# Later batches' context products moved into the passes, three of eight masks on ScalarE, and a new order on every engine

## The chip, the cores and the metric
One core of one Trainium2 chip runs the whole kernel. The metric is the time of one execution on the device in microseconds (us), median of the runs. PE is TensorE, DVE is VectorE, ACT is ScalarE, POOL is GpSimd, SP is SyncE, which issues some of the transfers.

## What is computed
The input x is 4 x 512 x 128 (float32), the context 4 x 154 x 96. Four residual steps follow one another, each on the layer-normed x:

```
x = x + tanh(g_xattn[0]) * cross_attention_8_heads_of_64(LN(x), ctx) 
x = x + tanh(g_ffn[0])   * (attention over the 16 heads of one token, then 8 experts weighted by a softmax gate)(LN(x))
x = x + tanh(g_xattn[1]) * cross_attention_16_heads_of_8(LN(x), ctx, mask)
x = x + tanh(g_ffn[1])   * product_key_experts(LN(x))
```

The last step is the one with most work. For each token and each of 8 heads it forms 32 + 32 key scores, keeps the top 16 of each, then the top 16 of the 16 x 16 sums, and mixes the rows of two tables of experts with gelu and softmax weights.

## The kernel before
**Tiles and stages.** The 2048 tokens are 16 tiles of 128 (`TILES`), four per batch. Each tile passes four stages: *a* (first attention, unit 0: `u0_`), *b* (head attention and gate), *c* (second attention, units 1 and 2: `u1_`, `u2_`, eight heads of 8 each) and *d* (product keys). In a step's name the letter ahead of the underscore is the stage.

**Setup.** Ahead of the tiles stands a block that folds weights and, in a loop over the four batches (`products(b)`, lines 359 to 411), computes what depends on the context alone: keys (`k`), keys folded with the query weights (`G`, line 221), second-attention keys (`KB`, line 314), values folded with the output weights (`VW`, lines 397 and 326) and block-diagonal second-attention values (`v_blk`, transposed into `VC`, lines 320, 388 and 330). One buffer `cbuf` holds the context of one batch.

**Passes.** Then every engine runs the same list of calls 22 times (16 tiles and `DEPTH` 6), `body(i)`, each call with its own lag: `d_floor(i - 4)` handles tile i - 4 in pass i. The order is a written list per engine; an engine issues in that order and waits on semaphores (`wait`, `done`). Tiles `score_banks`, `bank7`, `bank3` and `bank4` of PSUM, and `prob_even`, `prob_odd` and `prob_t`, are shared between steps; `SHARED` says in what turn.

**The product-key steps.** With product keys, DVE finds top values (`d_top`, lines 1330 to 1334), the candidates' top 16 (`d_ctop`, lines 1366 to 1370), the normaliser (`d_zinv`) and scales one set of exponentials (`d_over`, line 1427, which releases the sums of that tile). It then writes the threshold `floor` (line 1414) and its negative `nfloor` (line 1418). POOL multiplies out the 32 x 32 grid of each head (`d_sums`, line 637, tile `sums`, 3 buffers). DVE masks it against the threshold (`d_mask`, line 1438, tile `wexp`, 4 buffers). PE turns and adds the eight masked grids in PSUM (`d_weights`, line 1049), DVE multiplies by gelu (`d_gw`, line 1448), and PE forms the output (line 1061). A routine for masks on ACT (`d_mask_act`: a Prelu, then a Relu) is written, but no pass calls it.

**The attentions.** PE writes scores, DVE takes the largest (line 1164), ACT the exponentials with their sums (line 715), eight calls per unit, each followed by a read of the accumulator. Unit 0 is normalised by POOL (`norm`, line 595). Units 1 and 2 are divided behind the values product (`unit_on`, line 1190) by reciprocals of ACT's sums. `c_res` (line 1201) adds stage c's result and stands behind a round trip PE, ACT, PE.

Of the kernel before, what the change touches and what calls it, by code (L numbers as in the profile page):

```python
# [6 lines left out]
BF16 = mybir.dt.bfloat16  # L7
# [5 lines left out]
P = 128  # L13
# [5 lines left out]
UNIT = 8  # L19
# [4 lines left out]
VN = UNIT * HD1  # L24
FH, FD = 16, 8
# [45 lines left out]

def flamingo_kernel(nc, d_x, d_ctx_t, d_mask, d_rows, d_cols, d_wk0, d_wqt0, d_wvt0, d_wout0, d_f_wq, d_f_wdt, d_f_wup, d_f_bd, d_f_wo, d_f_wg, d_f_we, d_wk1, d_wqt1, d_wv1, d_wo1, d_pk_wq, d_pk_keys, d_pk_down, d_pk_up, d_out):
    es = ExitStack()
    with es:
# [12 lines left out]
        VW = sb("VW", [P, BATCH, CHUNKS * D])  # L87
        VC = sb("VC", [P, BATCH, 2, CHUNKS * VN])
# [17 lines left out]
        up = sb("up", [P, GRID // P, D])  # L106

# [3 lines left out]


        with ExitStack() as tmp:
# [16 lines left out]
            wv1 = scratch("wv1", [CD, P])  # L130
# [32 lines left out]
            @block.sync  # L163
            def _(sp):

                sp.dma_start(f_wdt[:, :], d_f_wdt).then_inc(fold_in, 16)
                sp.dma_start(f_wup[:, :], d_f_wup).then_inc(fold_in, 16)
                sp.dma_start(f_bd[:, :], d_f_bd).then_inc(fold_in, 16)
                sp.dma_start(pk_wq[:, :, :], d_pk_wq).then_inc(fold_in, 16)
                sp.dma_start(pk_keys[:, :, :], d_pk_keys).then_inc(fold_in, 16)  # L170
                sp.dma_start(row_sb[:, :], d_rows).then_inc(small, 16)
                sp.dma_start(col_sb[:, :], d_cols).then_inc(small, 16)
                sp.dma_start(mask8[:, :, :], d_mask[0:1, :, :]).then_inc(small, 16)
                sp.dma_start(wqkv[:, 0:D], d_f_wq).then_inc(small, 16)
                sp.dma_start(wg[:, :], d_f_wg).then_inc(small, 16)

                sp.dma_start(cbuf[:, :], d_ctx_t[0, :, :]).then_inc(ctx_in, 16)
                for b in range(1, BATCH):

                    sp.wait_ge(BT.sem, BT.after("vw0", b - 1))  # L180
                    sp.dma_start(cbuf[:, :], d_ctx_t[bass.ds(b, 1), :, :].rearrange("a c m -> (a c) m"))\
                        .then_inc(ctx_in, 16)
                sp.wait_ge(xt_in, 32)
# [1398 lines left out]
```

## Time and profile before
| | us |
|---|---|
| median of 3 runs | 976.75 (970.99 to 977.0) |
| the profiled execution | 975.85 |
| its span, first to last instruction | 974.1 |
| setup, until the first tile's first step | 85.9 |
| DVE, PE, POOL, ACT busy | 744.1, 766.9, 539.3, 444.1 |

A pass is best measured from one tile's first `sums` to the next tile's. In rows of a timeline, "x3" merges three instructions of one kind, and the bracket tells how long the engine sat idle just ahead and what released it. Busy shares mix setup, fill, steady passes and drain, so the rows below are taken stage by stage.

### The profile page before, as it was taken

To read this page: it belongs to the slowest core of one execution; us is meant where nothing else is said; L and a number is where in the kernel's file an instruction comes from. 1 tells how busy PE (TensorE), PEld (TensorE's weight loads), DVE (VectorE), ACT (ScalarE), POOL (GpSimd) and SP (SyncE) were. 2 spreads that over 40 slices of the span, in tenths; PEclk is the share of its full clock that TensorE was granted. 3 is DMA by queue.
4 is the path that set the end of the run, shared out by engine and by line. 5 is a ranking of instruction groups with operands and counts; after the bars stand their busy time and mean duration, and the time that the engine had idled before them with its cause. 6 is when DMAs were issued, how large, how long until landed. Compare 5 with 4: busy or idle time off the path is not lost.

```text
span 974.1 us, 15362 instructions
## 1 busy us (share of the span) xinstructions
PE 766.9 (79%) x4446; PEld 607.2 (62%) x4446; DVE 744.1 (76%) x2760; ACT 444.1 (46%) x1479; POOL 539.3 (55%) x298
## 2 busy tenths in 40 slices
PE   5996557878888888888888888878888888786836
PEld 4884334546666666666666666757675757574735
DVE  2353133687979797979797979797988888888887
ACT  1122144546464646464646464646455555544311
POOL 0000332376675757585848484848484848482735
PEclk9998565859797979798989888898889888878868
DMA  7000000000000000000000000000000000000000
GB/s 213 7 14 0 1 0 1 1 1 1 1 4 1 4 1 4 1 4 1 4 1 4 1 4 1 4 1 4 1 4 1 3 1 4 1 3 1 4 1 5
DMA packets 5397, 7.68 MB, mean 8 GB/s; under 512 B 929, under 2 KB 4258, under 8 KB 5122
## 3 DMA queue, kind: packets, MB, share of 16 engines
q10 hardware_dynamic: 1584, 3.83, 1.3%
q1 hardware_dynamic: 3730, 2.87, 1.2%
q8 instruction: 36, 0.59, 0.3%
q14 instruction: 47, 0.39, 0.1%
HBM read 5.66 MB, written 1.05 MB: 7 GB/s over the span
## 4 chain that ended last, share of the span: by engine, by line
POOL 39%; issue 27%; DVE 14%; PE 8%; ACT 3%; POOLq 0%; DVEq 0%; ACTq 0%
POOL sums L637 22%; POOL prod L621 7%; POOL prob_even L595 4%; DVE cand L1368 2%; POOL rs_a L571 2%; DVE nmax L1164 2%; POOL rs_c L571 2%; DVE cbest L1370 1%; DVE cbest L1366 1%; DVE cand L1385 1%; DVE wexp L1438 1%; POOL rs_b L571 1%; PE ps L925 1%; PE ps L943 1%; PE ps L1049 1%
## 5 line engine op out<-in xcount | busy, mean ns | idle before, releaser
L637 POOL TENSOR_TENSOR sums<-sim 128x1024 f32<-128x1024 f32 x128 | 289.7, 2280 | 53.8 <-DVE floor L1414 33.4
L1438 DVE SCALAR_TENSOR_TENSOR wexp<-sums,floor 128x1024 f32<-128x1024 f32 x128 | 203.1, 1600 | 0.0
L1049 PE MATMUL ps<-ident,wexp 128*128 128x128 f32 x1024 | 152.4, 307 | 11.8 <-DVE wexp L1438 11.8
L1049 PEld LDWEIGHTS ps<-ident,wexp 128*128 128x128 f32 x1024 | 140.9, 162 | 31.1 <-issue 16.7
L728 ACT ACTIVATE prob_t<-ps 128x512 f32<-128x512 f32 x144 | 75.4, 524 | 147.0 <-PE ps L925 147.0
L608 POOL TENSOR_TENSOR prod<-qkv 128x1024 f32<-128x1024 f32 x32 | 74.5, 2348 | 68.9 <-DVE qkv L1208 68.9
L715 ACT ACTIVATE prob_even<-ps,nmax 128x154 f32<-128x154 f32 x256 | 95.3, 402 | 26.1 <-DVE nmax L1166 26.1
L943 PE MATMUL ps<-VC,prob_t 128*128 128x64 f32 (+1 forms) x640 | 95.9, 318 | 9.6 <-ACT prob_t L728 9.6
L943 PEld LDWEIGHTS ps<-VC,prob_t 128*128 128x128 f32 (+1 forms) x640 | 92.9, 232 | 13.9 <-ACT prob_t L728 13.9
L621 POOL TENSOR_TENSOR prod<-att,qkv 128x1024 f32<-128x1024 f32 x32 | 74.6, 2351 | 34.8 <-ACT att L755 34.8
L1164 DVE TENSOR_REDUCE nmax<-ps 128x6 f32<-128x924 f32 x48 | 53.4, 1113 | 29.3 <-PE ps L912 20.4
L925 PE MATMUL ps<-ident,prob_even 128*128 128x128 f32 x320 | 59.3, 306 | 14.0 <-POOL prob_even L595 7.3
L571 POOL TENSOR_TENSOR rs_a<-var_a,half 128x1 f32<-128x1 f32 x16 | 20.5, 1282 | 84.9 <-DVE var_a L1155 84.9
L571 POOL TENSOR_TENSOR rs_c<-var_c,half 128x1 f32<-128x1 f32 x16 | 15.6, 975 | 90.8 <-DVE var_c L1155 90.8
L1061 PE MATMUL ps<-up,gel 128*128 128x128 f32 x256 | 56.8, 412 | 9.9 <-DVE gel L1448 9.8
L925 PEld LDWEIGHTS ps<-ident,prob_even 128*128 128x128 f32 x320 | 40.7, 154 | 32.9 <-issue 15.6
L1061 PEld LDWEIGHTS ps<-up,gel 128*128 128x128 f32 x256 | 52.9, 316 | 11.8 <-DVE gel L1448 11.7
L1007 PE MATMUL ps<-we,av_t 128*128 128x512 f32 x64 | 37.2, 664 | 26.6 <-ACT y_g L807 18.1
L715 ACT ACTIVATION_READ_ACCUMULATOR prob_even<-ps,nmax 128x1 f32 x256 | 56.3, 220 | 0.0
L715 ACT ACTIVATE prob_odd<-ps,nmax 128x154 f32<-128x154 f32 x128 | 47.7, 399 | 10.2 <-DVE nmax L1166 10.2
L571 POOL TENSOR_TENSOR rs_b<-var_b,half 128x2 f32<-128x2 f32 x16 | 12.7, 796 | 66.6 <-DVE var_b L1151 66.6
L925 PE MATMUL ps<-ident,prob_odd 128*128 128x128 f32 (+1 forms) x160 | 29.6, 303 | 21.7 <-ACT prob_t L728 11.0
(207 smaller groups left out, 1585.3 us busy)
## 6 DMA issues: line engine op xcount, KB each, us to landing
xs<-in_x ACTq DMA_DIRECT2D x1, 1024.0 KB, 13.0
out_x<-xs SPq DMA_DIRECT2D x16, 64.0 KB, 1.5
cbuf<-in_ctx_t SPq DMA_DIRECT2D x4, 153.8 KB, 2.2
pk_wq<-in_pk_wq SPq DMA_DIRECT2D x1, 512.0 KB, 6.5
we<-in_f_we ACTq DMA_DIRECT2D x1, 512.0 KB, 9.0
down<-in_pk_down ACTq DMA_DIRECT2D x1, 512.0 KB, 10.4
up<-in_pk_up ACTq DMA_DIRECT2D x1, 512.0 KB, 11.4
row_sb<-in_rows SPq DMA_DIRECT2D x1, 326.0 KB
```

What stands on the lines that cost most here:

```text
L571: pool.tensor_tensor(out_[:, 0:n], in_[:, 0:n], half[:, 0:n], ALU.pow).then_inc(done(name), 1)
L608: pool.tensor_tensor(prod[:, k, :].rearrange("p (h g d) -> p h g d", g=FH, d=FD), q.unsqueeze(2).to_broadcast([P, n, FH, FD]), kk.unsqueez ...
L621: pool.tensor_tensor(prod[:, k, :].rearrange("p (h d g) -> p h d g", g=FH, d=FD), att[:, k * n:(k + 1) * n, :].unsqueeze(2).to_broadcast([ ...
L637: pool.tensor_tensor(sums[:, h % NSUM, :, :], sim[:, h, :].unsqueeze(2).to_broadcast([P, KEYS, KEYS]), sim[:, PH + h, :].unsqueeze(1).to_b ...
L715: ins = act.activation(prob[u][:, h * CTX:(h + 1) * CTX], ps[:, h // 3, (h % 3) * CTX:(h % 3 + 1) * CTX], ACT.Exp, bias=nmax[:, u, h:h + 1 ...
L728: act.activation(prob_t[:, 4 * r:4 * r + n, :], ps[:, BANK7, 0:n * P].rearrange("p (c n) -> p c n", n=P), ACT.Copy).then_inc(done(f"u{u}_a ...
L925: mm = pe.transpose(ps[0:n, BANK7, (c % 4) * P:(c % 4 + 1) * P], prob[u][:, c * P:c * P + n], ident[:, :])
L943: mm = pe.matmul(ps[:, BANK7, 0:VN], prob_t[0:n, c, :], VC[0:n, b, u - 1, c * VN:(c + 1) * VN], start=(c == 0), stop=(c == CHUNKS - 1))
L1049: mm = pe.matmul(ps[:, WBANK + c // 4, (c % 4) * P:(c % 4 + 1) * P], wexp[:, h % NEXP, c * P:(c + 1) * P], ident[:, :], is_transpose=True, ...
L1061: mm = pe.matmul(ps[:, BANK4, 0:D], gel[:, c, :], up[:, c, :], start=(c == 0), stop=(c == GRID // P - 1))
L1164: dve.tensor_reduce(nmax[:, u, 0:6], ps[:, 0:2, 0:3 * CTX].rearrange("p k (h m) -> p k h m", m=CTX), X_AXIS, ALU.max, negate=True)
L1438: dve.scalar_tensor_tensor(out=wexp[:, h % NEXP, :], in0=e, scalar=floor[:, h:h + 1], in1=e, op0=ALU.is_ge, op1=ALU.mult).then_inc(done(f" ...
```

## The change
1. The setup computes only batch 0's context products. For batches 1 to 3, 20 new steps (`x_`) do them inside the passes, at tiles 0, 4 and 8; `G` and `KB` keep room for four batches, `VW` and `VC` for two. SP loads `cbuf` in the passes. The setup's loads come in another order (context first), and a different split of PSUM banks is used.
2. Units 1 and 2 get their sums of exponentials from 8 columns of ones in `VC` (72 columns in place of 64); ACT's accumulator is no longer read there, and the reciprocal is taken in `unit_on` from PSUM. ACT signals after heads 3, 6 and 7, so that PE can begin turning earlier. Unit 0 stays as it was.
3. Masks 1, 4 and 7 of each tile are made on ACT (two instructions each), the other five on DVE. `sums` has 4 buffers, `wexp` 6.
4. Three small DVE instructions take another form: `mx` and `nfloor` by a reduction, `nb_b` as two single columns.
5. The list of calls of every engine, the lags, and the turns in `SHARED` are new.

```diff
-        NSUM, NEXP = 3, 4
+        NSUM, NEXP = 4, 6
...
-                for b in range(BATCH):   # setup, ACT, DVE and PE alike
...
+        def next_batch(t):
+            return 0 <= t < TILES - PER_BATCH and t % PER_BATCH == 0
+        def prepared(eng, name, t):
+            if t % PER_BATCH == 0:
+                wait(eng, name, t - PER_BATCH)
...
+            def ctx_w(g, t):
+                if not next_batch(t):
+                    return
+                pe.wait_ge(ctx_in, 32 + 16 * (t // PER_BATCH + 1))
+                vacated(pe, f"x_w{g}", t)
+                ctx_values(pe, g, BANK7).then_inc(done(f"x_w{g}"), 1)
...
                 for h in range(UNIT):
+                    if u == 0:
+                        ins = act.activation(x, y, ACT.Exp, bias=nmax[:, u, h:h + 1], accum_out=rsum[:, h:h + 1])
+                    else:
+                        ins = act.activation(x, y, ACT.Exp, bias=nmax[:, u, h:h + 1])
...
-                        mm = pe.matmul(ps[:, BANK7, 0:VN], prob_t[0:n, c, :], VC[0:n, b, u - 1, c * VN:(c + 1) * VN],
+                        mm = pe.matmul(ps[:, BANK7, 0:VZ], prob_t[0:n, c, :], VC[0:n, b % SLOTS, c, u - 1, :],
...
+                dve.reciprocal(rinv[:, u, :], ps[:, BANK7, VN:VZ]).then_inc(done(f"u{u}_rec"), 1)
...
-                dve.tensor_copy(mx[:, :].unsqueeze(2), best[:, :, 0:1]).then_inc(done("d_mx"), 1)
+                dve.tensor_reduce(mx[:, :], best[:, :, 0:1], X_AXIS, ALU.max).then_inc(done("d_mx"), 1)
...
-                dve.tensor_scalar(nfloor[:, :], floor[:, :], -1.0, None, ALU.mult).then_inc(done("d_nfl"), 1)
+                dve.tensor_reduce(nfloor[:, :], floor[:, :].unsqueeze(2), X_AXIS, ALU.max, negate=True).then_inc(done("d_nfl"), 1)
...
             def body(i):        # ACT
+                exps(2, i - 3)
+                d_mask_act(1, i - 4)
+                prob_out(2, 0, i - 3)
+                b_aexp(i - 2)
+                prob_out(2, 1, i - 3)
+                d_mask_act(4, i - 4)
+                prob_out(2, 2, i - 3)
+                b_resid(i - 2)
+                exps(0, i - 1)
+                oc_out(i - 3)
```

**ACT, the middle of a pass.** Unit 2's exponentials (8 calls), the copies of the turned probabilities, stage b's exponentials `att`, unit 0's exponentials. Before:

```order
L715 ACTIVATE prob_even,rsum<-ps,nmax 128x154 x8
L728 ACTIVATE prob_t<-ps 128x512
L755 ACTIVATE att<-att 128x256
L684 ACTIVATE xr_b<-xs,nb_b,rs_b 128x128
L728 ACTIVATE prob_t<-ps 128x512
L728 ACTIVATE prob_t<-ps 128x256
L715 ACTIVATE prob_even,rsum<-ps,nmax 128x154 x8
L746 ACT_TABLE_LOAD
```

Now:

```order
L739 ACTIVATE prob_even<-ps,nmax 128x154 x8
L853 ACTIVATE wexp<-sums,nfloor 128x1024
L856 ACTIVATE wexp<-wexp,floor 128x1024
L754 ACTIVATE prob_t<-ps 128x512
L781 ACTIVATE att<-att 128x256
L754 ACTIVATE prob_t<-ps 128x512
L853 ACTIVATE wexp<-sums,nfloor 128x1024
L856 ACTIVATE wexp<-wexp,floor 128x1024
L754 ACTIVATE prob_t<-ps 128x256
L703 ACTIVATE xr_b<-xs,nb_b,rs_b 128x128
L737 ACTIVATE prob_even,rsum<-ps,nmax 128x154 x8
L843 ACTIVATE av_ct<-ps 128x128
```

Two masks now stand ahead of the first and the last copy of unit 2's probabilities; no table load comes with them.

**DVE, from unit 2's division to the residual x2.** `rinv` and `av_c` are unit 2's reciprocal and division, `xs<-xs,ps` is `c_res`, `x` is x2. Before:

```order
L1190 TENSOR_TENSOR av_c<-ps,rinv 128x64
L1174 RECIPROCAL rinv<-rsum 128x8
L1268 TENSOR_TENSOR av<-av,arec 128x128
L1132 BN_AGGR mv_a<-stat_a 128x2
L1201 TENSOR_TENSOR xs<-xs,ps 128x128
```

Now:

```order
L1326 RECIPROCAL rinv<-ps 128x8
L1329 TENSOR_TENSOR av_c<-ps,rinv 128x64
L1368 TENSOR_REDUCE av<-prod 128x64
L1399 RECIPROCAL arec<-asum 128x16
L1340 TENSOR_TENSOR xs<-xs,ps 128x128
```

One large reduction now stands between unit 2's division and `c_res`.

**PE, scores of units 1 and 2 in a pass that prepares a batch.** `ps<-cw,cbuf` are the context's value products. Before:

```order
L910 MATMUL ps<-KB,q_t 128x308
L886 MATMUL ps<-ident,xn_b 128x128
L967 MATMUL ps<-wqkv,xt_b 128x384
L1049 MATMUL ps<-ident,wexp 128x128 x24
```

Now:

```order
L999 MATMUL ps<-KB,q_t 128x308
L167 MATMUL ps<-cw,cbuf 128x128 x7
L974 MATMUL ps<-ident,xn_b 128x128
L1141 MATMUL ps<-ident,wexp 128x128 x8
L1059 MATMUL ps<-wqkv,xt_b 128x384
```

The products stand ahead of stage b's turn, and the eight-instruction groups of `wexp` are spread out.

## Rows read from the trace of the kernel before

**Rows 1.** Windows over fill, one steady pass and drain; columns as its header says.

```profile
core 0: us, PE busy (x) PEld busy (x) DVE busy (x) ACT busy (x) POOL busy (x), PEclk, DMA share, GB/s
85.50:204.30 118.80, 74.49 (x292) 47.51 (x294) 48.60 (x213) 45.77 (x172) 37.33 (x26) 0.65 0.00 1
405.00:455.00 50.00, 42.18 (x250) 33.68 (x248) 43.29 (x169) 26.70 (x91) 33.64 (x19) 0.86 0.01 2
805.00:974.00 169.00, 122.42 (x732) 102.01 (x726) 140.81 (x463) 61.77 (x192) 96.97 (x47) 0.81 0.01 3
```

**Rows 2.** Timeline of POOL: start, length, instruction, idle ahead; first sums of six tiles.

```profile
204.29 1.91 POOL L637 TENSOR_TENSOR sums<-sim 128x1024 f32<-128x1024 f32 x1 [0.36 <-DVE floor L1414]
...
405.50 5.64 POOL L637 TENSOR_TENSOR sums<-sim 128x1024 f32<-128x1024 f32 x3 [0.36 <-DVE floor L1414]
412.44 2.88 POOL L637 TENSOR_TENSOR sums<-sim 128x1024 f32<-128x1024 f32 x1 [1.29 <-DVE wexp L1438]
...
455.53 1.91 POOL L637 TENSOR_TENSOR sums<-sim 128x1024 f32<-128x1024 f32 x1 [0.36 <-DVE floor L1414]
...
804.79 5.64 POOL L637 TENSOR_TENSOR sums<-sim 128x1024 f32<-128x1024 f32 x3 [0.36 <-DVE floor L1414]
...
943.03 20.88 POOL L637 TENSOR_TENSOR sums<-sim 128x1024 f32<-128x1024 f32 x8 [15.85 <-DVE floor L1414]
```

**Rows 3.** Timeline of DVE in the pass from 405 us.

```profile
405.53 1.90 DVE L1418 TENSOR_SCALAR nfloor<-floor 128x8 f32<-128x8 f32 x1
...
426.33 0.29 DVE L1201 TENSOR_TENSOR xs<-xs,ps 128x128 f32<-128x128 f32 x1 [1.59 <-PE ps L960]
...
432.33 0.17 DVE L1307 RECIPROCAL b_sc<-b_sc 128x1 f32<-128x1 f32 x1 [1.44 <-ACT gate L786]
...
441.71 1.27 DVE L1438 SCALAR_TENSOR_TENSOR wexp<-sums,floor 128x1024 f32<-128x1024 f32 x1
```

**Rows 4.** Groups by line and shape: count, busy us, mean ns, idle ahead.

```profile
L1438 DVE SCALAR_TENSOR_TENSOR wexp<-sums,floor 128x1024 f32<-128x1024 f32 x128 | 203.1, 1600 | 0.0
L1418 DVE TENSOR_SCALAR nfloor<-floor 128x8 f32<-128x8 f32 x16 | 30.4, 1903 | 0.6
L1299 DVE TENSOR_REDUCE b_sc<-gate 128x1 f32<-128x8 f32 x16 | 2.6, 161 | 0.5
L715 ACT ACTIVATION_READ_ACCUMULATOR prob_even<-ps,nmax 128x1 f32 x256 | 56.3, 220 | 0.0
```

**Rows 5.** Timeline of ACT, PE and DVE in the setup.

```profile
23.40 1.11 ACT L207 ACTIVATE cw<-ps,tg 96x1024 f32<-96x1024 f32 x1 [7.00 <-PE ps L349]
...
24.61 4.34 PE L367 MATMUL ps<-cbuf,wk 96*64 96x154 f32 x16 [1.31 <-DVE down L306]
...
43.88 2.31 PE L367 MATMUL ps<-cbuf,wk 96*64 96x154 f32 x16
...
47.74 3.96 PE L397 MATMUL ps<-cw,cbuf 96*128 96x128 f32 x34
...
49.57 2.72 DVE L320 TENSOR_TENSOR v_blk<-row_sb,blk 128x2464 f32<-128x2464 f32 x1 [0.46 <-ACT row_sb L219]
...
51.63 2.36 PE L406 MATMUL ps<-kt,wqt 64*128 64x154 f32 x16
...
53.92 1.31 PE L388 MATMUL ps<-ident,v_blk 128*128 128x128 f32 x10
...
57.45 2.31 PE L367 MATMUL ps<-cbuf,wk 96*64 96x154 f32 x16
```

**Rows 6.** Timeline of PE and DVE: first matmul, first step of a tile.

```profile
10.18 1.22 PE L340 MATMUL ps<-f_wup,f_wdt 64*128 64x256 f32 x2 [10.18 <-DMA pk_keys<-in_pk_keys]
...
85.94 0.29 DVE L1123 BATCH_NORM_STATS2 stat_a<-xs 128x6 f32<-128x128 f32 x1 [0.35 <-PEq L113]
```

**Rows 7.** Timeline of PE: the same output product in a steady pass and at the end.

```profile
411.25 3.75 PE L1061 MATMUL ps<-up,gel 128*128 128x128 f32 x16
...
969.80 2.05 PE L1061 MATMUL ps<-up,gel 128*128 128x128 f32 x16 [1.31 <-DVE gel L1448]
```

More of the change, by code:

```diff
@@ L108, in bank, with ctx_keys @@
+        far_row = sb("far_row", [1, BATCH, CTX], BF16)
+        mark_row = sb("mark_row", [1, ROWS_C], BF16)
         def bank(n, cols=BANK):
             return ps[:, n, 0:cols]
+        ctx_in = sem("ctx_in")
+        def ctx_keys(pe, bank_):
+            for h in range(UNIT):
+                mm = pe.matmul(ps[0:HD0, bank_ + h // 3, (h % 3) * CTX:(h % 3 + 1) * CTX], wk0[:, h * HD0:(h + 1) * HD0],
+                               cbuf[:, P:P + CTX], start=True, stop=True)
+            return mm
@@ new lines, in ctx_values @@
+        def ctx_values(pe, g, bank_):
+            for c in range(4 * g, min(4 * g + 4, CHUNKS)):
+                heads = [h for h in range(UNIT) if h * CTX < (c + 1) * P and (h + 1) * CTX > c * P]
+                for h in heads:
+                    off = P + c * P - h * CTX
+                    mm = pe.matmul(ps[:, bank_, (c % 4) * D:(c % 4 + 1) * D], cbuf[:, off:off + P], cw[:, h * D:(h + 1) * D],
+                                   start=(h == heads[0]), stop=(h == heads[-1]))
+            return mm
@@ L175, in _ @@
[L175 to L183, printed above, removed]
+                sp.dma_start(pk_wq[:, :, :], d_pk_wq).then_inc(keys_in, 16)
@@ L306, in _ @@
+                for b in range(SLOTS):
+                    ins = dve.tensor_copy(VC[:, b, :, :, VN:VZ],
+                                          heads_of[:, :, :].unsqueeze(2).to_broadcast([P, CHUNKS, 2, UNIT]))
+                ins.then_inc(V("ones"), 1)
+                dve.wait_ge(late, 16 * 3)
+                dve.tensor_scalar(we[:, :], we[:, :], g2, None, ALU.mult).then_inc(V("we"), 1)
                 dve.tensor_scalar(down[:, :], down[:, :], g3, None, ALU.mult).then_inc(V("down"), 1)
@@ new lines, in _ @@
+                pe.matmul(ps[:, 4, 0:P], wqt1[:, :], ident[:, :], start=True, stop=True).then_inc(T("wq1"), 1)
+                pe.wait_ge(V.sem, V.after("wk", 0))
+                ctx_small(pe, 0, 3).then_inc(T("kv"), 1)
+                pe.wait_ge(wt0, 16 * 3)
+                for h in range(UNIT):
+                    mm = pe.matmul(ps[0:CD, 5 + h // 4, (h % 4) * D:(h % 4 + 1) * D], wvt0[:, h, :], wout0[:, h, :],
+                                   start=True, stop=True)
+                mm.then_inc(T("cw"), 1)
@@ new lines, in _ @@
+                pe.wait_ge(A.sem, A.after("kt0", 0))
+                ctx_scores(pe).then_inc(T("g0"), 1)
+                pe.wait_ge(fold_in, 16 * 3)
+                pe.matmul(ps[:, 7, 0:2 * D], f_wdt[:, :], f_wup[:, :], start=True, stop=True)
+                pe.matmul(ps[:, 7, 2 * D:4 * D], f_bd[:, :], f_wup[:, :], start=True, stop=True).then_inc(T("wdu"), 1)
+                pe.wait_ge(A.sem, A.after("cw", 0))
+                pe.wait_ge(V.sem, V.after("wq1", 0))
+                for g, bank_ in enumerate([5, 6, 4]):
+                    mm = ctx_values(pe, g, bank_)
@@ L410, in _ @@
-                for b in range(BATCH):
-                    products(b)
+                pe.wait_ge(V.sem, V.after("v_blk", 0))
+                pe.wait_ge(A.sem, A.after("g0", 0))
+                for g in range(3):
+                    mm = ctx_turn(pe, g, g)
+                mm.then_inc(T("vc"), 1)
         xn = {s: sb(f"xn_{s}", [P, D]) for s in "abcd"}
```

718 lines of the change are left out of this document (398 added, 320 removed), and 25 rows, old and new, of tables (LINES, SHARED).

## Prediction

> **What bounds the kernel now.** I first read the windows, to split the span into stages. Setup lasts until 85.9 us [rows 6]. The fill, until the first tile's sums, lasts 118.4 us. Then come steady passes, and a drain of 169.3 us from the sums of tile 12 to the end [rows 2]. The reader should see that 12 passes take 804.79 - 204.29 = 600.5 us, 50.0 us each, and that the passes are regular.
>
> Second, the steady pass itself [rows 1]: DVE is busy 43.3 of 50 us, PE 42.2, POOL 33.6, ACT 26.7. Third, DVE's timeline, for what fills the other 6.7 us. No single wait does. Its largest are 1.59 us for `c_res` and 1.44 us for the gate's exponential [rows 3]; the rest are smaller waits of the same kind. So the pass is DVE's list of work, 43.3 us, plus about 6.7 us of round trips to PE, ACT and POOL. The chain of waits gives POOL the largest share, but POOL's sums are released by DVE's threshold each time [rows 2]: POOL is on the chain because DVE hands it over late, and it idles 16 us a pass.
>
> PE looks as full as DVE, but some of its 42.2 us is slow clock. The granted clock is 0.86 of full in that pass [rows 1], and the same 16 matmuls take 3.75 us in the pass and 2.05 us at the end [rows 7].
>
> **The change, part by part.** The sum is made against the profiled execution, 975.85 us, which is its span of 974.1 plus 1.75. It lies 0.9 us under the median.
>
> *Setup.* The three later batches repeat at 57.45 - 43.88 = 13.57 us [rows 5], so without them 3 x 13.57 = 40.7 us go, and the setup would end at 45.2. The new order loads the context first, and PE need not wait until 10.18 us for the folded keys' transfer [rows 6]; I take a start near 5. Against that, the folding of `wc` now ends the list, and three scalings of tables (about 0.7 us each) wait behind it. PE's work until then ran at half rate: 4.34 us for keys that later take 2.31 [rows 5]. If it stays slow, the setup ends at about 46; if it speeds up midway, at 34. I take 40: **-46 us** (-40 to -52).
>
> *DVE's list.* Three of eight masks leave, 3 x 1.60 = 4.8 us a tile [rows 4]. `nfloor` takes 1.90 us on 8 columns, on all 16 tiles alike, and the first sum on POOL, which starts at the same time, takes 1.91: it ends as that ends [rows 2, 3]. As a reduction of the same size it should take 0.16 [rows 4], which is -1.7 us. Splitting `nb_b` adds 0.2. The list falls from 43.3 to 36.6, and say 37.0 with the reciprocals now read from PSUM.
>
> The Trainium skill ("SBUF — State Buffer", Who interferes with whom) names the mechanism: a `tensor_scalar` in a two-port mode blocks against a POOL instruction, and a reduction never does. By that rule `nfloor` loses its wait wholly; without the rule, if the reduction waited as well, 1.7 us a pass would stay, some 26 us in all.
>
> *DVE's waits.* I walk the new list with the old lengths. `c_res` still waits for a round trip (PE turn, ACT copy, PE product); one reduction covers it, but the last copy of unit 2's probabilities now stands behind mask 4 on ACT, so some 1.5 us remain. x2 waits about 0.9, its square sum 0.5. The gate's logits follow directly, with nothing between to hide the POOL power: about 0.8. The gate's exponential costs 1.4 as before, the rest about 1.3. Together 6.4 us against 6.7. The pass becomes 37.0 + 6.4 = **43.4 us**, 6.6 less; over 12 passes -79 us. The bounds are 3.5 us of waits (the long ones covered) and 9.1 (PE behind, below).
>
> *ACT.* The 16 accumulator reads of units 1 and 2 go. They take 0.22 us each but partly overlap; I count -1.5 us a pass. Each mask on ACT is two instructions over 1024 columns. The nearest row is a scaled copy of 1024 columns, 1.11 us [rows 5]: 3 x 2 x 1.1 = +6.6. ACT goes from 26.7 to 31.8 of 43.4 us, beside other work; its cost is the delay of what stands behind it, counted above.
>
> *PE.* Eight more columns in 20 products are small beside a matmul that costs its issue: taken as nothing, since PE waits elsewhere in the pass. If that cover is gone, it is 20 x 2 passes of 8 columns, a few tenths of a microsecond.
>
> *POOL.* Same instructions, other order. Four `sums` buffers let the fourth start without the 1.29 us wait for mask 0 [rows 2]. This is off the path, so nothing.
>
> *Context in the passes.* Per batch, PE needs 3.9 us (keys and small products, 43.88 to 47.74), 4.0 (value products), 2.4 (scores) and 1.3 (one set of turns where there were two): 11.6 in all [rows 5]. DVE needs half of the 2.72 us of `v_blk` and 1.2 for `KB`, 2.6 together. Batch 1 falls into the fill, where PE is busy 74 of 119 us [rows 1]: +3. Batches 2 and 3 fall into steady passes, where neither DVE nor a warm PE has much room. I take half of PE's time, 6 us each: +12 together, so **+15**. Below, DVE's 2.6 alone give +5; above, all PE time gives +26.
>
> *Fill.* Its length is the latency of one tile through stages a, b and c to the threshold. The new lists keep three full passes between unit 0's maximum and that threshold, so I keep 118 (110 to 126).
>
> *Drain.* The passes of tiles 12 to 14 shrink as the steady one does, a little less each, 18 us together. The last tile's eight sums take 20.88 us for 8 [rows 2]; with three masks off DVE they meet fewer of them: -2. **-20**.
>
> Sum: 974.1 - 46 - 79 - 20 + 15 = 844, plus 1.75: about **845 us**, a seventh less.
>
> **The rivals.** A microsecond of pass counts 12 times in the steady part and about 3.4 times in the drain, so 15.4 us.
>
> *PE becomes the bound (0.20).* In a pass of 43.4 us, PE's present 42.2 us [rows 1] leave it almost no room. It fits only if its slow stretches get fast. For: the fast rate of [rows 7] and a denser pass. Against: PE still waits for ACT and DVE many times, and the clock falls after such gaps. If half of its present idle 7.8 us stays on unchanged busy time, the pass is 46.1: 845 + 2.7 x 15.4 = 887.
>
> *The new order also covers the waits (0.15).* With 3.5 us of waits the pass is 40.5: 845 - 45 = 800. For: most waits are round trips that one instruction in between would hide. Against: the gate's two steps still stand bare.
>
> *The pass keeps its 50 us (0.04).* DVE's savings turn into waits at the same round trips: 845 + 102 = 947.
>
> *Each of the five DVE masks waits out a whole sum on POOL (0.03).* Masks now average 1.60 against 1.27 undisturbed [rows 3, 4], so one in six of a sum's length is lost. Were it 1.91 each, five masks would cost 15.9 where I count 8.0: pass 51.3, 845 + 122 = 967. The skill's same section says the later of the two fully blocks, which would give this if every mask met a sum; the rows bear it out only in part.
>
> *Slower: ACT's order sets the pass (0.03).* Mask 4 waits on ACT for the fifth sum, and behind it stand unit 2's last copy and unit 0's exponentials, for which PE and then DVE wait. If DVE's savings are all lost there and the three masks' 6.6 us lie on the path, the pass is 56.6: 845 + 203 = 1048. It decides from a pass of 51.9 us on, since 845 + 8.5 x 15.4 = 976. Against it speaks ACT's 23 us of idle time in a pass [rows 1].
>
> My own case has 0.55, with a range of its own from 818 to 868.
>
> **How the numbers follow.** The predicted time is the likeliest case, 845. The range reaches just past the centres of the two nearest rivals, 798 to 890, and leaves out half of each, and the rest: about 0.2. What this kernel's measurement can tell from no change is about 1%. Only the last rival is slower; the fourth ends 1% below the time before, so its upper edge gives the 0.01 of no change: faster 0.96, same 0.01, slower 0.03.
>
> **What would show it.** The first tile's step at 34 to 46 us; the first sums 110 to 126 us behind it; `nfloor` at 0.2 us; DVE busy near 37 us in a pass and idle 6; first sums of successive tiles 43 us apart, longer by some 3 to 6 us where a batch is prepared; ACT's masks at 1.1 us an instruction; PE busy below 40 us a pass. It would be wrong first in the waits: if the pass lies far from 43, the busy time of DVE will be as said and its idle time not.

## The result: 923.9 us, and the profile after

| | us |
|---|---|
| before, median of 4 runs made beside the changed kernel (970.99 to 977.0) | 976.1 |
| changed, median of 4 runs (921.91 to 925.98) | 923.9 |
| ratio, 95% interval | 0.948 [0.944, 0.952] |
| the profiled execution of the changed kernel, its span | 921.91, 920.2 |

Faster by 5.2%, where I had forecast 845 us (798 to 890): the direction was right, the size far off. The windows of the changed kernel, over the fill, two steady passes without context and the drain; they answer to [rows 1].

```profile
core 0: us, PE busy (x) PEld busy (x) DVE busy (x) ACT busy (x) POOL busy (x), PEclk, DMA share, GB/s
42.50:161.70 119.20, 80.58 (x327) 54.46 (x328) 48.36 (x215) 42.67 (x143) 33.73 (x24) 0.70 0.01 2
657.92:703.64 45.72, 36.09 (x251) 28.22 (x251) 38.14 (x166) 31.85 (x81) 33.34 (x20) 1.00 0.01 3
703.64:750.37 46.73, 38.98 (x251) 30.15 (x251) 38.16 (x163) 31.89 (x81) 32.84 (x19) 0.93 0.01 3
750.37:920.20 169.83, 117.82 (x759) 96.84 (x759) 120.09 (x458) 88.35 (x187) 99.35 (x50) 0.86 0.01 3
```

DVE works 38.1 us in both passes. The second is 1 us longer, and the granted clock is 0.93 in it instead of 1.00. POOL's first sums of tiles 0, 1, 12 and 15, answering to [rows 2]:

```profile
161.70 3.78 POOL L656 TENSOR_TENSOR sums<-sim 128x1024 f32<-128x1024 f32 x2
...
217.93 3.78 POOL L656 TENSOR_TENSOR sums<-sim 128x1024 f32<-128x1024 f32 x2
...
750.37 1.91 POOL L656 TENSOR_TENSOR sums<-sim 128x1024 f32<-128x1024 f32 x1
...
890.84 18.92 POOL L656 TENSOR_TENSOR sums<-sim 128x1024 f32<-128x1024 f32 x8 [14.59 <-DVE floor L1553]
```

The twelve passes up to tile 12 take 750.37 - 161.70 = 588.7 us, where they took 600.5. The first tile's first step and the small instructions, from DVE's timeline, answer to [rows 6] and [rows 3]:

```profile
42.54 0.29 DVE L1259 BATCH_NORM_STATS2 stat_a<-xs 128x6 f32<-128x128 f32 x1
...
659.89 0.16 DVE L1557 TENSOR_REDUCE nfloor<-floor 128x8 f32<-128x8 f32 x1
...
669.50 0.21 DVE L1326 RECIPROCAL rinv<-ps 128x8 f32<-128x8 f32 x1 [0.94 <-PE ps L1035]
...
671.25 2.93 DVE L1577 SCALAR_TENSOR_TENSOR wexp<-sums,floor 128x1024 f32<-128x1024 f32 x1
...
679.70 1.22 DVE L1368 TENSOR_REDUCE av<-prod 128x64 f32<-128x1024 f32 x1 [0.74 <-POOL prod L640]
...
681.00 0.23 DVE L1340 TENSOR_TENSOR xs<-xs,ps 128x128 f32<-128x128 f32 x1
...
686.12 0.23 DVE L1435 SCALAR_TENSOR_TENSOR gate<-ps,b_sc,bg 128x8 f32<-128x8 f32 x1 [1.17 <-POOL b_sc L590]
...
687.10 0.16 DVE L1446 RECIPROCAL b_sc<-b_sc 128x1 f32<-128x1 f32 x1 [0.55 <-ACT gate L812]
...
688.69 1.40 DVE L1469 MAX8 best<-sim 128x8 f32<-128x32 f32 x14 [1.18 <-ACT sim L763]
```

And the groups that answer to [rows 4], with POOL's products beside them:

```profile
L1577 DVE SCALAR_TENSOR_TENSOR wexp<-sums,floor 128x1024 f32<-128x1024 f32 x80 | 132.9, 1665 | 1.7 <-POOL sums L656 1.7
L640 POOL TENSOR_TENSOR prod<-att,qkv 128x1024 f32<-128x1024 f32 x32 | 92.7, 2917 | 25.7 <-ACT att L781 25.7
L853 ACT ACTIVATE wexp<-sums,nfloor 128x1024 f32<-128x1024 f32 x48 | 55.7, 1161 | 22.0 <-POOL sums L656 22.0
L856 ACT ACTIVATE wexp<-wexp,floor 128x1024 f32<-128x1024 f32 x48 | 55.2, 1149 | 1.6
```

`nfloor` takes 0.16 us and ACT's masks 1.15 an instruction, as predicted. DVE's masks still average 1.67 us against 1.27 undisturbed.

Stage by stage:

| stage | before | predicted | after | predicted minus after |
|---|---|---|---|---|
| until the first tile's step | 85.9 | 40 | 42.5 | -2.5 |
| fill | 118.4 | 121.4 | 119.2 | +2.2 |
| 12 passes | 600.5 | 520.8 + 12 = 532.8 | 588.7 | -55.9 |
| drain | 169.3 | 149.3 | 169.8 | -20.5 |

So nearly all of the miss of 77 us (845.2 for the profiled execution's 921.9) lies in the passes and in the drain.

### The profile page after: what moved, and what is told of

Same layout as the page of the kernel before. It is cut to its first block, busy times and chain, and to the rows that moved or that the text cites. A ratio compares the mean times of both kernels' runs of the same rounds, so it can differ in the third digit from the quotient of the medians.

```text
span 920.2 us, 15190 instructions
## 1 busy us (share of the span) xinstructions
PE 722.2 (78%) x4406; PEld 566.0 (62%) x4406; DVE 642.0 (70%) x2713; ACT 532.3 (58%) x1340; POOL 530.2 (58%) x298
## 4 chain that ended last, share of the span: by engine, by line
POOL 48%; issue 31%; PE 8%; DVE 6%; ACT 2%; POOLq 0%; DVEq 0%; ACTq 0%
POOL sums L656 22%; POOL prod L627 9%; POOL prod L640 8%; POOL prob_even L614 3%; POOL rs_d L590 2%; DVE wexp L1577 1%; PE ps L1016 1%; PE ps L1001 1%; POOL rs_b L590 1%; POOL b_sc L590 1%; PE ps L1032 1%; POOL rs_a L590 1%; ACT prob_even L737 1%; PE ps L1188 1%; PE ps L1141 1%
## 5 line engine op out<-in xcount | busy, mean ns | idle before, releaser
L656 POOL TENSOR_TENSOR sums<-sim 128x1024 f32<-128x1024 f32 x128 | 254.3, 2004 | 26.0 <-DVE floor L1553 14.6
L1577 DVE SCALAR_TENSOR_TENSOR wexp<-sums,floor 128x1024 f32<-128x1024 f32 x80 | 132.9, 1665 | 1.7 <-POOL sums L656 1.7
L640 POOL TENSOR_TENSOR prod<-att,qkv 128x1024 f32<-128x1024 f32 x32 | 92.7, 2917 | 25.7 <-ACT att L781 25.7
L1035 PE MATMUL ps<-VC,prob_t 128*128 128x72 f32 (+1 forms) x640 | 81.8, 286 | 10.6 <-ACT prob_t L754 10.3
L853 ACT ACTIVATE wexp<-sums,nfloor 128x1024 f32<-128x1024 f32 x48 | 55.7, 1161 | 22.0 <-POOL sums L656 22.0
L856 ACT ACTIVATE wexp<-wexp,floor 128x1024 f32<-128x1024 f32 x48 | 55.2, 1149 | 1.6
L737 ACT ACTIVATE prob_even<-ps,nmax 128x154 f32<-128x154 f32 x128 | 47.7, 399 | 8.5 <-DVE nmax L1303 7.9
L590 POOL TENSOR_TENSOR rs_d<-var_d,half 128x1 f32<-128x1 f32 x16 | 24.6, 1538 | 38.8 <-DVE var_d L1290 38.8
L1016 PE MATMUL ps<-ident,prob_odd 128*128 128x128 f32 (+1 forms) x160 | 31.1, 316 | 16.1 <-ACT xt_a L713 6.4
L1368 DVE TENSOR_REDUCE av<-prod 128x64 f32<-128x1024 f32 x32 | 38.7, 1211 | 6.9 <-POOL prod L640 6.9
L1358 DVE TENSOR_REDUCE att<-prod 128x128 f32<-128x1024 f32 x32 | 38.2, 1212 | 6.3 <-POOL prod L627 6.3
```

The source lines that it names most:

```text
L590: pool.tensor_tensor(out_[:, 0:n], in_[:, 0:n], half[:, 0:n], ALU.pow).then_inc(done(name), 1)
L640: pool.tensor_tensor(prod[:, k, :].rearrange("p (h d g) -> p h d g", g=FH, d=FD), att[:, k * n:(k + 1) * n, :].unsqueeze(2).to_broadcast([ ...
L656: pool.tensor_tensor(sums[:, h % NSUM, :, :], sim[:, h, :].unsqueeze(2).to_broadcast([P, KEYS, KEYS]), sim[:, PH + h, :].unsqueeze(1).to_b ...
L737: ins = act.activation(x, y, ACT.Exp, bias=nmax[:, u, h:h + 1], accum_out=rsum[:, h:h + 1])
L853: act.activation(wexp[:, h % NEXP, :], e, ACT.Prelu, bias=nfloor[:, h:h + 1], alpha=STEEP)\
L856: act.activation(wexp[:, h % NEXP, :], wexp[:, h % NEXP, :], ACT.Relu, bias=floor[:, h:h + 1])\
```

## The experiments

Passes are measured from one tile's first sums to the next tile's, as before.

### Without the context in the passes
```diff
         def next_batch(t):
-            return 0 <= t < TILES - PER_BATCH and t % PER_BATCH == 0
+            return False
...
         def batch_of(t):
-            return t // PER_BATCH
+            return 0
```


> The change without any context product inside the passes: all 16 tiles use batch 0's products (the other batches' products are left out). Theory A (in-pass products cost what the long passes of the changed kernel's trace show, 56.2 - 46 in the first pass and 3.9+1.5+3.7+4.6 and 4.1+1.5+3.7+2.3 in the next eight): 35 us less than the changed kernel, about 889; all passes 46. Theory B (the prediction's price, half of PE's time hidden): 15 us less, about 909.

Measured: 900.9 us (895.1 to 905.5), ratio 0.924 [0.919, 0.928]. The kernel is 23 us faster, between the two expectations; in the profiled executions 6.7 us until the first sums (at 154.96) and 15.8 in the passes. Not all of it need be the context's, since the first sums move by 5 us between kernels with the same fill (below), and the clock differs too. The passes that remain are not equal, although every one has the same work:

```profile
254.38:301.09 46.71, 38.97 (x251) 30.15 (x251) 38.19 (x166) 31.90 (x81) 33.34 (x19) 0.93 0.01 2
301.09:351.85 50.76, 43.19 (x245) 34.71 (x245) 40.62 (x166) 31.89 (x81) 33.43 (x20) 0.81 0.01 2
```

Same columns as the windows above. The longer pass has the lower granted clock (0.81): a first sign that the clock counts.

### The three small instructions in their old forms, and in the kernel before in their new
```diff
# old forms in the changed kernel (mx and nb_b likewise); "before_forms" is the reverse edit in the kernel before
-                dve.tensor_reduce(nfloor[:, :], floor[:, :].unsqueeze(2), X_AXIS, ALU.max, negate=True)
+                dve.tensor_scalar(nfloor[:, :], floor[:, :], -1.0, None, ALU.mult)
```


> The change with the old forms of nfloor, mx and nb_b. Theory B (DVE's list sets the pass, as predicted): nfloor takes 1.9 again, +1.7 us a pass, 15.4 passes' worth, about 950. Theory A (a loop sets the pass that runs through POOL's list from rs_b to the normalisation, then PE and DVE back to rs_b; DVE idles 8.6 us in a pass, and what it does early in a pass is hidden): 0 to 8 us more, 924 to 932.

> The kernel before, with only the three small instructions in their new forms (mx and nfloor as reductions, nb_b as two columns). Theory B (DVE's list of work sets the pass, in the old order too): nfloor falls from 1.90 to 0.16 us, 1.7 us a pass; 15.4 x 1.7 = 26 us less: about 950 us. Rival (in the old order the 1.9 us of nfloor hid inside DVE's waits; its gain of 26 us in the changed kernel is one of the new order alone): 970 to 976 us.

Measured: old forms 949.9 us, 0.974 [0.972, 0.977], 26 us slower, as Theory B said. New forms in the kernel before: 976.5 us, 1.001 [0.998, 1.003]: no gain at all. DVE's timeline tells why; first the kernel before, then the same with new forms:

```profile
755.10 1.90 DVE L1418 TENSOR_SCALAR nfloor<-floor 128x8 f32<-128x8 f32 x1
...
760.66 1.27 DVE L1438 SCALAR_TENSOR_TENSOR wexp<-sums,floor 128x1024 f32<-128x1024 f32 x1
```

```profile
752.93 0.16 DVE L1419 TENSOR_REDUCE nfloor<-floor 128x8 f32<-128x8 f32 x1
...
756.94 2.69 DVE L1439 SCALAR_TENSOR_TENSOR wexp<-sums,floor 128x1024 f32<-128x1024 f32 x1
```

The first mask stands 5.56 us behind `nfloor`'s start before and 4.01 us with the new form. POOL's three sums end at 5.64. Now the mask meets the last of them, and waits for its end: 1.42 of the 1.74 us are given back in the next instruction of the same kind, as busy time. That is one pass. Over the whole run all masks together grew from 203.1 to 215.3 us, 12 of the 28 us that `nfloor` gave up on 16 tiles; in the twelve passes DVE's busy time fell by 7.7 us (518.7 to 511.0) and their length by 0.5. So part of the gain came back as blocked masks, and the rest became idle time at later waits.

### Masks without a second operand (no blocking between DVE and POOL)
```diff
-                dve.scalar_tensor_tensor(out=wexp[...], in0=e, scalar=floor[:, h:h + 1], in1=e, ...)
+                dve.tensor_reduce(wexp[:, h % NEXP, :], e.unsqueeze(2), X_AXIS, ALU.max)
```


> The change with the five DVE masks a tile replaced by a reduction over one element, which reads one SBUF operand (the mask itself is left out on these five). If DVE masks and POOL's products block one another: masks fall from 1.67 to about 1.2 us, POOL's two products from 2.92 and 2.77 to 2.35, the pass by 2 to 3 us, about 885. If the long masks and products are their own length: masks stay near 1.6, nothing moves, 924.

Measured: 901.8 us (900.9 to 904.9), 0.926 [0.923, 0.929]: 22 us. Masks take 1.21 us, POOL's products 2.35 (2.92 and 2.77 in the changed kernel), and passes without context 44.9 at a granted clock of 1.00, 0.8 us less than the changed kernel's 45.7 at the same clock. Some 15.4 x 0.8 = 12 of the 22 us are thus the blocking; the rest was not taken apart.

### POOL's normalisation of unit 0 made small
```diff
-                pool.tensor_tensor(pr, pr, rinv..., ALU.mult)
+                pool.tensor_tensor(pr[:, :, 0:1], pr[:, :, 0:1], rinv..., ALU.mult)
```


> The change with POOL's normalisation of unit 0 shrunk from 1232 to 8 columns (the rest of the normalisation is left out): POOL's list is 1.9 us shorter, DVE's is unchanged. Theory A (POOL is on the loop): 1.9 x 15.4 = 29 us less, about 895. Theory B (DVE's list and its waits set the pass, POOL is off the path): within 5 us of 924.

Measured: 924.2 us (918.3 to 931.5), 0.948 [0.942, 0.955]. No change within some 7 us, where Theory A had 29: that product, at the end of POOL's row, is off the path.

### All masks back on DVE, and mask 7 alone
```diff
-                d_mask_act(1, i - 4)          # ACT; 4 and 7 likewise
...
                 d_mask(6, i - 5)              # DVE; 1 behind 0 and 4 behind 3 likewise
+                d_mask(7, i - 5)
```


> The changed kernel with masks 1, 4 and 7 back on DVE, directly behind masks 0, 3 and 6. Theory B (DVE's list sets the pass): 3 x 1.67 = 5.0 us more on DVE; 5.0 x 15.4 = 77 us more: about 1001 us, pass 51. Rival 1 (ACT, 6.9 us lighter, gives back half in shorter waits): about 962. Rival 2 (the move of the masks bought nothing, the clock of PE sets the pass): 924.

> The changed kernel with mask 7 alone back on DVE, directly behind mask 6. Theory B (DVE's list sets the pass): 1.28 to 1.67 us more a pass, 20 to 26 us: 944 to 950 us. Rival 1 (DVE's idle time there takes it up, since ACT's exponentials come 2.3 us earlier without the mask): 924 us. Rival 2 (an instruction on DVE costs more than its length, as for the three masks together: 8 us a pass for 5): 1.6 x that, about 960 us.

Measured: three masks 1047.6 us, 1.074 [1.071, 1.078], 124 us more than the changed kernel, where I had 77 at most. Passes are 58 us: DVE's busy time rose by the 5.0 us expected (38.1 to 43.1), and its idle time from 7.6 to 14.9. One mask: 944.8 us (938.8 to 950.2), 0.969 [0.963, 0.975], 21 us, as Theory B said. So mask 7 costs about its length, and by subtraction masks 1 and 4 at those places cost twice theirs. Part of that may be the clock, granted at 0.76 in these passes; no run separates the two. PE's and then DVE's timeline with all three on DVE:

```profile
754.83 1.38 PE L1185 MATMUL ps<-up,gel 128*128 128x128 f32 x10 [1.88 <-DVE gel L1584]
```

```profile
761.65 0.21 DVE L1323 RECIPROCAL rinv<-ps 128x8 f32<-128x8 f32 x1 [3.21 <-PE ps L1032]
768.32 1.12 DVE L1298 TENSOR_REDUCE nmax<-ps 128x6 f32<-128x924 f32 x1 [3.56 <-PE ps L998]
```

PE stands behind `gel`, which mask 1 delays, and DVE then idles for unit 1's values and unit 0's scores, which stand behind that on PE. With the masks at these places on DVE, the new order is 7% slower than the kernel before: it pays only together with the masks on ACT.

### ACT's masks behind unit 2's last copy, always and in the last passes only
```diff
                 exps(2, i - 3)
-                d_mask_act(1, i - 4)
                 prob_out(2, 0, i - 3)
                 b_aexp(i - 2)
                 prob_out(2, 1, i - 3)
-                d_mask_act(4, i - 4)
                 prob_out(2, 2, i - 3)
+                d_mask_act(1, i - 4)
+                d_mask_act(4, i - 4)
                 b_resid(i - 2)
# "drain": the same for i >= 17 alone; on POOL, for i >= 18, d_sums(6) ahead of rsqrt_var("d")
```


> The changed kernel with ACT's masks 1 and 4 moved behind unit 2's third copy. Theory C (in the drain a pass is the latency of one tile from unit 1's maximum to its sums, and the two masks, 4.6 us, lie on it between unit 2's exponentials and its values): steady passes as they are, the drain passes of tiles 13 and 14 down from 47 to about 43: some 10 us less, 914. Rival 1 (other waits of the drain end last): 924. Rival 2 (in steady passes POOL's sums and PE's groups of wexp come later by the delayed masks): pass +1 us, 935 to 940.

> The changed kernel with another order in its last passes alone (from the one that has tile 14 in unit 2 on): on ACT masks 1 and 4 behind unit 2's third copy, and on POOL sum 6 ahead of rs_d in the very last ones. There unit 0 has no tile left, so that nothing of unit 0 stands behind the masks. Theory C' (in the drain a pass is one tile's latency, with 4.6 us of ACT's masks on it, and sim of the last tile waits 2.4 us for POOL's late sums): steady passes unchanged, the time from the first sums of tile 12 to the end 169.8 - 6 = 164 us; about 917 us. Rival (other waits end last): drain 169 to 170, about 924 us.

Measured: always, 989.8 us, 1.015 [1.011, 1.019], 66 us slower, worse than any expectation. Passes are 51 us. PE's and then DVE's timeline in one of them:

```profile
789.99 0.77 PE L1052 MATMUL ps<-wo,av_ct 128*128 128x128 f32 x2 [3.54 <-ACT av_ct L843]
```

```profile
790.79 0.29 DVE L1340 TENSOR_TENSOR xs<-xs,ps 128x128 f32<-128x128 f32 x1 [2.67 <-PE ps L1052]
```

Between unit 2's copies the masks fill time in which ACT waits for PE anyway. Behind them they push unit 0's exponentials and `av_ct`, and `c_res` waits 2.67 us where it waited for nothing. In the last passes only, where unit 0 has no tile left: 914.5 us (913.2 to 921.1), 0.940 [0.936, 0.943], and from tile 12's sums to the end it is 165.4 us for 169.8. The gain lies in the pass of tile 14; in the pass of tile 13, where ACT's masks were moved too, there is none (46.9 us for 46.8). The other 5 us came ahead of the first sums (at 156.6 us), where nothing was changed. That pass in the changed kernel and then in the edited one:

```profile
842.92:890.84 47.92, 32.13 (x194) 26.23 (x192) 27.88 (x132) 20.53 (x38) 17.69 (x10) 0.75 0.01 2
```

```profile
839.71:882.52 42.81, 29.64 (x193) 25.35 (x192) 27.02 (x132) 20.65 (x38) 17.59 (x9) 0.82 0.01 2
```

No engine is busy more than 32 of 48 us there: the pass is one tile's latency. The edit moves two things in it, and the traces take them apart. Of the 5.1 us, 1.6 are there before unit 2's exponentials, ahead of anything that was moved in this pass. Another 1.9 lie between these and unit 2's last copy, where ACT's two masks had stood (4.6 us long, in part in ACT's waits for PE). 0.5 lie behind it, and 1.1 at the copy of `sim`, which waited for POOL's late sums. ACT in the changed kernel and then in the edited one:

```profile
876.34 0.60 ACT L763 ACTIVATE sim<-ps 128x512 f32<-128x512 f32 x1 [2.37 <-POOL sums L656]
```

```profile
868.02 0.60 ACT L766 ACTIVATE sim<-ps 128x512 f32<-128x512 f32 x1 [1.30 <-PE ps L1127]
```

### Extra matmuls where PE waits
```diff
+            def fill(n, t):
+                for _k in range(n):
+                    pe.matmul(ps[:, WBANK, 0:P], zero[:, :], ident[:, :], is_transpose=True, start=False, stop=False, ...)
...
+                fill(8, i - 5)
                 turn("c", i - 3)
```


> The changed kernel with 25 extra matmuls a pass, which add zeros to the banks of the masked grids, ahead of five places where PE waits (8 ahead of stage c's turn, 6 of stage b's, 3 of unit 1's first turn, 6 of unit 2's values, 2 of wo's product); about 3.3 us of PE a pass at 0.13 us each. Theory D (the stretches of half clock lengthen the passes: those without context take 45.7 us at a granted clock of 1.00, 46.7 at 0.93, 50.8 at 0.81): granted clock 0.95 or more everywhere, the 12 passes together 10 to 20 us shorter: about 908 us. Rival (the low clock only follows from waits that other engines set; the extra matmuls delay what stands behind them): 924 to 950 us, with passes no shorter where the clock is full.

> The changed kernel with the extra matmuls of the kernel with 25 of them a pass, and the other order of the last passes: both together. If their gains (13 and 9 us) are independent: 902 us. If a shorter drain only moves the stretches of half clock: about 908.

> As the one with both, and 8 more extra matmuls a pass, ahead of stage b's turn of av (3), of x2 (3) and of the gate's logits (2), where the half clock still begins in every second pass. Theory D: those passes fall from 46.7 to 45.7 us, about 895 us. Rival (the matmuls stand in the chain of stage b and delay it by about 0.13 us each): pass +0.5 to +1, 905 to 915 us.

Measured: 25 extra matmuls 910.6 us (909.8 to 912.2), 0.934 [0.931, 0.937]; with the drain's order 906.4, 0.929 [0.926, 0.931]; with 8 more 903.4 us (900.8 to 903.65), 0.926 [0.923, 0.928], the fastest of the versions that leave nothing out. It is 20 us below the changed kernel, though PE does more. The profiled executions (899.1 and 920.2 us of span) take it apart: 2.6 us ahead of the first sums, 11.5 in the twelve passes, 7.0 in the drain, of which 4.4 came with the drain's order alone. With only 25 extra matmuls the twelve passes gained 3.9 us and not the 10 to 20 expected, since every second pass without context still took 46.7 us at a clock of 0.93. The 8 more took that away, as Theory D said (45.7), though the total fell between the two expectations (895 and 905). Two passes without context and three of those that prepare a batch in that version:

```profile
599.11:644.84 45.73, 39.64 (x285) 31.80 (x286) 38.09 (x166) 31.85 (x81) 33.34 (x19) 1.00 0.01 3
644.84:690.59 45.75, 39.66 (x285) 31.81 (x286) 38.10 (x166) 31.85 (x81) 33.36 (x19) 1.00 0.01 3
261.81:309.96 48.15, 41.91 (x301) 33.83 (x302) 36.83 (x166) 33.11 (x83) 32.53 (x20) 1.00 0.01 3
309.96:358.16 48.20, 43.51 (x314) 35.39 (x315) 40.39 (x169) 33.48 (x84) 34.22 (x20) 1.00 0.00 1
358.16:407.35 49.19, 42.92 (x318) 35.29 (x317) 36.80 (x166) 33.94 (x86) 32.51 (x20) 1.00 0.03 8
```

In these passes PE is at the upper level (2.4 GHz, granted clock 1.00), and every pass without context takes 45.7 us. So what the changed kernel's passes take above this (46.7 without context, 50.0 for 48.15 with it) is the clock's, and the 45.7 is not. Here the context costs 2.4 + 2.5 + 3.5 us, and 0.5 in the next pass, 8.9 a batch.

### A mask moved into DVE's idle place
```diff
                 b_mean_square(i - 3)
+                d_mask(6, i - 5)
                 b_logits(i - 3)
...
-                d_mask(6, i - 5)
```


> The changed kernel with mask 6 on DVE moved up from the middle of the top values to the place between the square sum of stage b and the gate's logits, where DVE idles 1.48 us. Theory A (a pass is DVE's list plus its open waits): the mask covers that wait but for 0.4 us, pass 0.8 us shorter, 15.4 x 0.8 = 12 us: about 912 us. Rival (the mask waits there for its sum on POOL, which stands behind rs_d, and pushes the gate and all behind it): 924 to 940 us.

Measured: 929.9 us (927.0 to 932.2), 0.954 [0.951, 0.957]: 6 us slower, the rival. A pass takes 46.39 us at a clock of 0.98 where it took 45.72 at 1.00. The mask waits for its sum on POOL, and the logits come 0.69 us later in the pass (28.89 for 28.20 us behind the first sums); at the mask's old place DVE now idles 0.8 us for ACT's exponential of `best`. The idle time was moved, not filled.

### One short sum on POOL, and mask 3 free of POOL
```diff
# POOL: all of sums set to zero once, at the start; d_sums
+            pool.memset(sums[:, :, :, :], 0.0)
...
+                n = 1 if h == 3 else KEYS
# DVE, d_mask
+                if h == 3: ins = dve.tensor_reduce(wexp[...], e.unsqueeze(2), X_AXIS, ALU.max)
```


> The changed kernel with sum 3 of each tile computed over 1 of its 32 rows (the buffers of the sums are zeroed once at the start; this part of the output is left out). POOL has 1.9 us less to do ahead of the attention products. Theory E (POOL's row of two sums, two products, three sums, two products is on the path, since DVE waits for the products): pass 0.7 to 1.9 us shorter, 895 to 913 us. Rival (POOL is off the path, as I predicted; its norm was): 924 us.

> The kernel with the short sum 3, and besides mask 3 as a reduction over single elements, which copies its sum and does not compare (this too is left out of the output). Theory F (the short sum made the kernel slower because POOL's second attention product then fell on mask 3, which waited for its end, 2.65 us where it took 1.62, just ahead of unit 2's division): mask 3 at 1.21 us, passes without context back to 45.7 or below, 905 to 924 us. Rival (the loss lies elsewhere, in the clock or in the start): 936 to 941 us.

> The changed kernel with mask 3 alone as a reduction that copies its sum and does not compare (left out of the output: the threshold of that mask). Theory F (mask 3 is on the path to unit 2's division): 0.4 us a pass less, about 918 us. Rival (DVE waits next for POOL's second attention product, 0.7 us, whatever comes ahead of it): 924 us.

Measured: the short sum alone 941.5 us (936.6 to 947.7), 0.967 [0.961, 0.972]: 18 us slower with 1.9 us less work a pass. With mask 3 free as well 910.9 us, 0.933 [0.929, 0.937]; mask 3 free in the changed kernel 906.5 us, 0.930 [0.926, 0.934]. POOL and then DVE in a pass with the short sum:

```profile
689.21 5.18 POOL L640 TENSOR_TENSOR prod<-att,qkv 128x1024 f32<-128x1024 f32 x2 [0.81 <-ACT att L783]
```

```profile
688.60 1.27 DVE L1579 SCALAR_TENSOR_TENSOR wexp<-sums,floor 128x1024 f32<-128x1024 f32 x1
...
692.83 2.65 DVE L1579 SCALAR_TENSOR_TENSOR wexp<-sums,floor 128x1024 f32<-128x1024 f32 x1
...
698.38 0.29 DVE L1342 TENSOR_TENSOR xs<-xs,ps 128x128 f32<-128x128 f32 x1
```

Mask 2 is now undisturbed (1.27 us for 2.93), but DVE then idles 1.13 us for unit 0's scores from PE, and mask 3 meets the second attention product and ends as that ends, at 694.4 plus its own length: 2.65 us for 1.6. Unit 2's division stands right behind it and is 0.8 us later in the pass, as is x2, for which PE works behind it. The pass takes 47.57 us where the changed kernel's takes 46.73 at the same clock (0.93): 15.4 x 0.84 = 13 of the 18 us. Of the rest, 2.6 stand ahead of the first sums, and no pass of it without context reaches a clock of 1.00. With mask 3 free the short sum does pay: the one pass without context at 1.00 takes 44.62 us, for 45.10 with mask 3 free alone, and the medians (910.9 and 906.5) do not show it, since the other passes ran at 0.86 to 0.93. Freed, mask 3 gives 45.10 us a pass where it was 45.72 at the same clock, 0.6 us of the 0.8 that freeing all five gives, and more than the 0.4 I expected. By the medians it is 17 of 22 us (each known to some 3 us), by the profiled executions 11 of 21.

## Why the prediction was wrong

**Setup (-46 predicted, -43.4 measured): right.** It ends at 42.5, inside the 34 to 46 given. **Fill: right** (119.2, with batch 1's share in it, for 121.4); in later kernels with the same work there the first sums came at 156.6 to 162 us, which I can't explain. **`nfloor`, ACT's masks: right** in length, 0.16 and 1.15 us. The Trainium skill's rule ("SBUF — State Buffer", Who interferes with whom), that a reduction is not blocked by POOL, agrees with the trace.

**The pass, 43.4 predicted, 45.7 at full clock: the step that failed is "the pass becomes 37.0 + 6.4".** DVE's list is 38.1, the idle time 7.6. Of the idle time, the five waits that I priced one by one (5.1 us) came to 2.3: `c_res` and x2 wait for nothing in the pass at 657.92, the square sum 0.6, the logits 1.2, the gate's exponential 0.55. "The rest about 1.3" came to 5.3, in waits that the walk had not listed, the largest of them 1.18 for ACT's copy of `sim`, 0.94 for unit 1's values and 0.74 for POOL's attention product. That the total came within 1.2 us was luck. Of the list's 1.1 us too many, 0.4 is a slip of mine: 43.3 - 4.8 - 1.7 + 0.2 is 37.0 and not 36.6, ahead of the 0.4 for the reciprocals. 0.6 is the masks: the five of the pass at 703.64 take 1.51, 2.93, 1.62, 1.28 and 1.28, together 8.6, where I counted 8.0. It was wrong to price a mask by its mean, since what it takes is set by where POOL stands when it starts. POOL's rows around the longest one, which DVE issues at 671.25:

```profile
667.26 5.83 POOL L656 TENSOR_TENSOR sums<-sim 128x1024 f32<-128x1024 f32 x3
673.06 6.61 POOL L640 TENSOR_TENSOR prod<-att,qkv 128x1024 f32<-128x1024 f32 x2
```

The mask takes 2.93 us and ends at 674.18, about its own length behind the end of the third sum at 673.1. The products, 2.35 us each where nothing disturbs them, then take 6.61 together: they wait for masks in turn. The same section of the Trainium skill says that the later one blocks fully, and the trace agrees for these two. I had it as a rival for every mask, and gave the mean for all; nearly a whole sum (1.7 us) is lost by one mask in five, and 0.2 to 0.35 by two more. It was also wrong to take POOL's row at nothing: its length stands in DVE's busy column ahead of unit 2's division, and in the 0.74 us for the attention product. Freeing all masks gave 0.8 us of a pass at full clock. Over 12 passes the 2.3 us too many in each are 28 us. That a pass is a list plus waits was right as a bookkeeping (old forms +26, mask 7 +21), and wrong as a rule to add by: new forms in the old order gave 0, a mask in an idle place +6, three masks +124 for 77 (the clock's share in that not known).

**The clock, no term at all.** I let the slow stretches of [rows 7] vanish with a denser pass. The passes to tile 12 take 588.7 us in the changed kernel and 577.2 in the one with 33 extra matmuls: 11.5 us. PE is not the bound, as my first rival had it: its busy time fell to 36.1 us. The product of [rows 7] does take 1.95 us in the pass at 703.64, as I hoped, but from 730 to 736 us of that pass the granted clock is 0.5 (the lower level, 1.2 GHz), behind 3 us in which PE was busy for 1.5. There DVE waits 1.48 us for the gate's logits on PE, where it waited 1.17 in the pass at full clock. That my rival's pass of 46.1 is close to the measured 45.7 and 46.7 is a coincidence of numbers.

**Context (+15 predicted, 23 measured).** In the fill it is 2 to 7 us for 3, by the first sums at 154.96 without it and 156.6 to 162 with it. In the passes it is 8.9 a batch for 6, at full clock. I took half of PE's 11.6 us; it comes to three quarters. On which waits it falls was not looked at.

**The first pass.** In the kernel before, and then in the changed one:

```profile
204.29:255.92 51.63, 41.72 (x241) 31.53 (x235) 42.98 (x166) 26.90 (x92) 32.70 (x18) 0.84 0.01 1
```

```profile
161.70:217.93 56.23, 46.68 (x255) 36.13 (x254) 34.97 (x164) 34.15 (x86) 31.21 (x20) 0.77 0.01 4
```

It stood 1.6 us above the mean before, and stands 10.5 above a full-clock pass now (8 without any context). I had it as a steady one. What share is the clock's and what the new lags' stays open; no run separates them.

**Drain (-20 predicted, +0.5 measured).** "The passes of tiles 12 to 14 shrink as the steady one does": the first does (45.7 for 50.1), the second hardly (46.8 for 47.4), and the third takes 47.9 where it was 40.7. The last tile is 1.7 us shorter (29.4 for 31.1), as I had it. With neighbours gone, no engine is full. The latency of one tile decides, and the new order had put 4.6 us of masks on ACT into it, and sums 6 and 7 behind `rs_d` on POOL. Moving the masks gave 1.9 us of that latency and moving sum 6 gave 1.1, of 5.1 in that pass. The rest of the 20 was not taken apart; with 33 extra matmuls as well the drain was 162.8 us, so the clock has a share.

These sum to 28 + 11.5 + 6 + 10.5 = 56 for the passes, and 20.5 for the drain. The sum closes because the first pass is its remainder; only the clock's term comes from a run made for it.

## What to carry to other kernels

Where two engines block each other on memory, the wait is booked as busy time and moves with the order: take the price of an instruction from the place where it will stand, and look at what the other engine runs at that moment, not at the mean. In a hand-ordered pipeline a microsecond put into one engine's list or taken out of it moved the time by between 0 and 1.6 us a pass, by where it stood; walk the first waiter, not the sum. Price the drain as one tile's latency through the new order, and keep the clock as a term of its own: here work of no use, put where PE waits, made the kernel faster.

## What the runs showed of the hardware

A stretch at half clock is cheap to avoid in this kernel: 33 matmuls that add zeros, about 3.6 us of PE's busy time in a pass (36.09 to 39.64), brought the granted clock to 1.00 in the passes where it was 0.93, and these from 46.7 to 45.7 us. Less work on one engine can cost time: with POOL 1.9 us lighter a pass, the kernel was 18 us slower, some 13 of them in passes where a mask had come to wait for a POOL instruction ahead of unit 2's division.
